# Query and key split into two float32r parts, with two heads in the two row halves of TensorE's array

**Profile.** One profiled execution on the slowest core, in us unless ns is written; L12 is line 12 of the kernel. 1 busy time (PEld: TensorE's weight loads), 2 busy tenths in 40 slices (PEclk: granted clock), 3 DMA queues, 4 the chain that ended last, 5 costly groups with the idle time before them and its releaser, 6 DMA issues. The chain is left out here.

```text
span 4510.4 us, 76203 instructions
## 1 busy us (share of the span) xinstructions
PE 3818.2 (85%) x22040; PEld 1756.6 (39%) x22040; DVE 3099.4 (69%) x7130; ACT 2104.7 (47%) x2661; POOL 831.5 (18%) x775
## 2 busy tenths in 40 slices
PE   2389889889888899679638999999999999998597
PEld 1144444444444444346422333333333333332364
DVE  5366656666666666667347888788788888885773
ACT  3044434444444444444223666566566566667442
POOL 2211111111111111046310111111111111110454
PEclk6599999999999999889857999999999999999798
DMA  4433333333333333023234333333333333330134
GB/s 147 83 56 57 60 60 68 64 59 57 60 60 63 56 56 56 20 71 97 70 99 63 60 59 60 55 58 56 57 56 56 57 56 56 56 56 20 56 117 126
DMA packets 204831, 293.07 MB, mean 65 GB/s; under 512 B 38948, under 2 KB 148392, under 8 KB 198312
## 3 DMA queue, kind: packets, MB, share of 16 engines
q1 hardware_dynamic: 192168, 254.75, 29.7%
q0 software_dynamic: 12288, 33.57, 2.6%
HBM read 185.97 MB, written 100.67 MB: 64 GB/s over the span
## 5 line engine op out<-in xcount | busy, mean ns | idle before, releaser
L901 DVE TENSOR_REDUCE b_part_max<-b_ps_m 128x1 f32<-128x512 f32 x2048 | 1284.2, 681 | 230.0 <-PE b_ps_m L751 222.5
L847 ACT ACTIVATE b_pt<-b_ps_s 128x1024 f32<-128x1024 f32 x1024 | 990.4, 1023 | 510.5 <-PE b_ps_s L809 510.0
L901 DVE TENSOR_REDUCE a_part_max<-a_ps_m 128x1 f32<-128x512 f32 (+3 forms) x1536 | 767.4, 548 | 236.4 <-PE a_ps_m L751 130.3
L847 ACT ACTIVATE a_pt<-a_ps_s 128x1024 f32<-128x1024 f32 (+3 forms) x768 | 601.4, 808 | 607.8 <-PE a_ps_s L812 375.0
L751 PE MATMUL b_ps_m<-b_kst,b_qst 96*128 96x512 bf16 x2048 | 703.1, 392 | 58.2 <-DVE b_part_max L901 33.1
L809 PE MATMUL b_ps_s<-b_qst,b_kst 99*128 99x512 bf16 x2048 | 612.6, 383 | 28.2 <-ACT b_pt L847 11.7
L826 PE MATMUL b_ps_c<-b_pt,b_v 128*32 128x512 f32 x4096 | 545.9, 605 | 1.0 <-ACT b_pt L847 1.0
L751 PE MATMUL a_ps_m<-a_kst,a_qst 96*128 96x512 bf16 (+3 forms) x1536 | 480.6, 346 | 60.4 <-DMA a_kst<-a_k_scratch 23.8
L809 PE MATMUL a_ps_s<-a_qst,a_kst 99*128 99x512 bf16 (+3 forms) x1536 | 434.5, 346 | 86.1 <-DMA a_qst<-a_mparts 60.2
L751 PEld LDWEIGHTS b_ps_m<-b_kst,b_qst 96*128 96x128 bf16 x2048 | 170.7, 97 | 668.8 <-DVE b_part_max L901 447.1
L826 PE MATMUL a_ps_c<-a_pt,a_v 128*32 128x512 f32 (+3 forms) x3072 | 328.7, 500 | 0.0
(11 more groups left out here) (181 smaller groups left out, 4424.7 us busy)
## 6 DMA issues: line engine op xcount, KB each, us to landing
a_qst<-a_q_scratch SPq DMA_DIRECT2D x192, 128.0 KB, 5.6
a_kst<-a_k_scratch SPq DMA_DIRECT2D x192, 128.0 KB, 5.9
b_qst<-b_q_scratch SPq DMA_DIRECT2D x192, 128.0 KB, 5.7
b_kst<-b_k_scratch SPq DMA_DIRECT2D x192, 128.0 KB, 6.0
ht_scratch<-n_hts SPq DMA_DIRECT2D x16, 1024.0 KB, 3.9
a_ht<-ht_scratch SPq DMA_DIRECT2D x16, 1024.0 KB, 4.9
b_ht<-ht_scratch SPq DMA_DIRECT2D x16, 1024.0 KB, 4.9
a_q_scratch<-a_parts SPq DMA_DIRECT2D x96, 128.0 KB, 2.4
```

Of the source, the lines that this page charges most:

```text
L847: nc.scalar.activation(pt[:, kt % 2, 2 * hp:2 * hp + 2, lo:HALF], ps_s[:, hp, :, lo:HALF], ACT.Exp).then_inc(S["exp_done"], 1)
L901: nc.vector.tensor_reduce(part_max[:, js % 2, h, i, c:c + 1], o[:, 0:keys], AX_X, ALU.max).then_inc(done, 1)
```

**Timings so far.**

| what | us |
|---|---|
| median of 3 runs | 4513.04 |
| span of the profiled execution (its own time is 4510.37) | 4510.4 |
| TensorE (PE) busy, x22040 | 3818.2 (85%) |
| VectorE (DVE) busy | 3099.4 (69%) |
| ScalarE (ACT) busy | 2104.7 (47%) |
| GpSimd (POOL) busy | 831.5 (18%) |
| L901, maxima of attention b, VectorE | 1284.2 |
| L751 and L809, scores of attention b, TensorE | 703.1 and 612.6 |
| L751 and L809, scores of attention a, TensorE | 480.6 and 434.5 |

**Task.**

```python
# attention a
Q = (x @ wq.T + bq).reshape(b, l, h, hd).transpose(0, 2, 1, 3)
K = (x @ wk.T + bk).reshape(b, l, h, hd).transpose(0, 2, 1, 3)
V = (x @ wv.T + bv).reshape(b, l, h, hd).transpose(0, 2, 1, 3)
scores = jnp.einsum('bhqd,bhkd->bhqk', Q, K) / scale
scores = jnp.where(causal[None, None], -1000000000.0, scores)
head_gates = jnp.einsum('bp,bph->bh', policy_w, gates)      # two small softmaxes of the mean token
scores = scores * head_gates[:, :, None, None]
out = jnp.einsum('bhqk,bhkd->bhqd', jax.nn.softmax(scores, axis=-1), V)
out = out.transpose(0, 2, 1, 3).reshape(b, l, d) @ wo.T + bo
# attention b
scores = jnp.einsum('bnqd,bnkd->bnqk', q, k) / jnp.sqrt(jnp.float32(h))
ctx = jnp.einsum('bnqk,bnkd->bnqd', jax.nn.softmax(scores, axis=-1), v)
```

**Modification.** Query and key become two parts each, kept in four bytes and read by TensorE as float32r. Three products of parts remain, 48 rows, and two rows for the maximum, so a head takes 50 of 64 rows; two heads lie in rows 0 to 63 and 64 to 127 of the array. The maxima are taken in an order that alternates between the two halves. A causal mask that was one 128-row bf16 matmul becomes two of 64 rows. The parts are split on GpSimd (two operations for each of query and key, none on VectorE), as is the maximum, which is then turned as two parts and copied out of PSUM by ScalarE instead of four VectorE operations. The weave has other weights.

```diff
-PARTS = 3
-PRODUCTS = [(0, 0), (0, 1), (1, 0), (1, 1), (0, 2), (2, 0)]
+PARTS = 2
+PRODUCTS = [(0, 0), (0, 1), (1, 0)]
 KS = HD * len(PRODUCTS)
+ROWS = P // 2
...
-SHIFT_AT = 6
+SHIFT_AT = 10
...
-COST = {"smax": 3, "project": 6, "values": 4, "ctx": 4, "masked": 3, "turn": 3, "out": 3, "shift": 3,
-        "split_hi": 3, "split_mid": 3, "combine": 1}
+COST = {"smax": 3, "project": 2, "values": 3, "ctx": 3, "masked": 2, "turn": 1, "out": 3, "shift": 1,
+        "combine": 1}
+
+def maxima_order(causal, j):
+    return [(j % 4, s, hp, i, c) for hp in range(2) for i in range(TH)
+            for c in range(1 if causal and j % 2 == 0 else 2) for s in range(2)]
...
-        parts = sb("parts", [P, 2, PARTS, L], BF16)
-        qst = sb("qst", [KS + PARTS, 3, 2, QH, HALF], BF16)
-        kst = sb("kst", [KS + PARTS, 3, QH, L], BF16)
+        hi = sb("hi", [P, 2, L])
+        qst = sb("qst", [P, 3, 2, 2, HALF])
+        kst = sb("kst", [P, 3, 2, L])
...
+            def q_rows(s, rows, buf, f, hp, at, n):
+                return qst[s * ROWS:s * ROWS + rows, buf, f, hp, at:at + n].bitcast(F32R)
+            def k_rows(s, rows, buf, hp, at, n):
+                return kst[s * ROWS:s * ROWS + rows, buf, hp, at:at + n].bitcast(F32R)
+            def block_mask(o, s, block2):
+                rows = slice(s * ROWS, (s + 1) * ROWS)
+                nc.tensor.matmul(o, C.ident2[rows, 0, :], block2[rows, 0, :], start=False, stop=False)
+                return nc.tensor.matmul(o, C.ident2[rows, 1, :], block2[rows, 1, :], start=False, stop=True)
...
-                    mm = nc.tensor.matmul(o[:, 0:keys], qst[0:KS, b3, t // TH, h, i * P:(i + 1) * P],
-                                          kst[0:KS, b3, h, c * HALF:c * HALF + keys], start=True, stop=not diagonal)
+                    mm = nc.tensor.matmul(o[:, 0:keys], q_rows(s, KS, b3, t // TH, hp, i * P, P),
+                                          k_rows(s, KS, b3, hp, c * HALF, keys), start=True, stop=not diagonal)
...
-                        for hh in range(2):
-                            h = 2 * hp + hh
-                            o = ps_s[:, hp, hh, :]
-                            mm = nc.tensor.matmul(o[:, lo:HALF], kst[:, b3, h, kt * P:(kt + 1) * P],
-                                                  qst[:, b3, j % 2, h, lo:HALF], start=True, stop=not diagonal)
-                            if diagonal:
-                                mm = nc.tensor.matmul(o[:, lo:lo + P], C.identb[:], C.block_kq[:],
-                                                      start=False, stop=True)
+                        for s in range(2):
+                            mm = nc.tensor.matmul(ps_s[:, hp, s, lo:HALF],
+                                                  k_rows(s, KS + PARTS, b3, hp, kt * P, P),
+                                                  q_rows(s, KS + PARTS, b3, j % 2, hp, lo, HALF - lo),
+                                                  start=True, stop=not diagonal)
+                        if diagonal:
+                            for s in range(2):
+                                mm = block_mask(ps_s[:, hp, s, lo:lo + P], s, C.block2_kq)
...
-                    link(nc.vector.tensor_copy(mp[:, 0, :], src))
-                    nc.vector.tensor_tensor(mrest[:], src, mp[:, 0, :], ALU.subtract).then_inc(done, 1)
...
-                    link(nc.vector.tensor_copy(mp[:, 1, :], mrest[:]))
-                    nc.vector.tensor_tensor(mp[:, 2, :], mrest[:], mp[:, 1, :], ALU.subtract).then_inc(S["parts_ready"], 1)
...
-                    nc.vector.tensor_copy(parts[:, arg, 0, :], q32[:, arg, :]).then_inc(S["split_hi"], 1)
...
-                    nc.vector.tensor_copy(parts[:, arg, 1, :], q32[:, arg, :]).then_inc(S["split_mid"], 1)
...
             def split(up):
                 for qk in range(2):
+                    pool.wait_ge(S["act_read"], projected(up, qk))
...
+                    nc.gpsimd.tensor_copy(hi[:, qk, :].bitcast(F32R), q32[:, qk, :]).then_inc(S["split_hi"], 1)
                     pool.wait_ge(S["split_hi"], up * 2 + qk + 1)
...
+                    nc.gpsimd.tensor_tensor(q32[:, qk, :], q32[:, qk, :], hi[:, qk, :],
                                             ALU.subtract).then_inc(S["split_lo"], 1)
+
+            def split_shift(p, j):
+                g = p * 4 + j
+                pool.wait_ge(S["maxima"], g + 1)
...
+                nc.gpsimd.tensor_copy(nsplit[:, j % 2, :, 0, :].bitcast(F32R), both).then_inc(S["shift_hi"], 1)
+                pool.wait_ge(S["shift_hi"], g + 1)
+                nc.gpsimd.tensor_tensor(nsplit[:, j % 2, :, 1, :], both, nsplit[:, j % 2, :, 0, :],
+                                        ALU.subtract).then_inc(S["shift_split"], 1)
```

More of the change, by code:

```diff
@@ L14 @@
 F32 = mybir.dt.float32
+F32R = mybir.dt.float32r
 BF16 = mybir.dt.bfloat16
@@ L195, in constants_phase @@
 def constants_phase(nc, sem, C, dram):
-    loaded, made, step = sem("c_loaded"), sem("c_made"), sem("c_step")
+    loaded, made, step, halved = sem("c_loaded"), sem("c_made"), sem("c_step"), sem("c_halved")
     with nc.Block() as block:
@@ L210, in _ @@
                 sp.dma_start(dst, src, allow_slow_non_contiguous=True).then_inc(loaded, 16)
+            sp.wait_ge(step, 6)
+            halves = [(C.ident2, C.identb), (C.block2_qk, C.block_qk), (C.block2_kq, C.block_kq)]
+            for dst, src in halves:
+                for s in range(2):
+                    for half in range(2):
+                        sp.dma_start(dst[s * ROWS:(s + 1) * ROWS, half, :],
+                                     src[half * ROWS:(half + 1) * ROWS, :]).then_inc(halved, 16)
+            sp.wait_ge(halved, 16 * 4 * len(halves))
             sp.wait_ge(loaded, 16 * len(loads))
@@ L383, in halfstep @@
     if not (last and j >= 2):
[L384 to L387, removed]
+        before += [("bank", "smax", x, "dve") for x in maxima_order(causal, smax_j)]
     extra = []
@@ L394, in halfstep @@
         for qk in range(2):
-            extra += [("bank", "project", (qk, 0), "act"), ("bank", "project", (qk, 1), "act"),
-                      ("step", "split_hi", qk, "dve"), ("step", "split_mid", qk, "dve")]
+            extra += [("bank", "project", (qk, 0), "act"), ("bank", "project", (qk, 1), "act")]
     if not last and j == 1:
@@ L402, in halfstep @@
     if not (last and j == 3):
-        before.insert(min(SHIFT_AT, len(before)), ("bank", "shift", (j + 1) % 4, "dve"))
+        before.insert(min(SHIFT_AT, len(before)), ("bank", "shift", (j + 1) % 4, "act"))
     n, m = len(before), len(extra)
@@ L445, in __init__ @@
         self.causal = causal
-        proj = [("bank", "project", (qk, h), "act") if h < 2 else
-                ("step", "split_hi" if h == 2 else "split_mid", qk, "dve") for qk in range(2) for h in range(4)]
+        proj = [("bank", "project", (qk, h), "act") for qk in range(2) for h in range(2)]
         vals = [("bank", "values", 0, "dve"), ("bank", "values", 1, "dve")]
-        smax = [("bank", "smax", (j, h, i, c), "dve") for j in range(2) for h in range(QH) for i in range(TH)
-                for c in range(1 if causal and j == 0 else 2)]
+        smax = [("bank", "smax", x, "dve") for j in range(2) for x in maxima_order(causal, j)]
         shift = [("step", "combine", 0, "dve")] + ([("step", "weight", 0, "act")] if causal else []) + [
-            ("bank", "shift", 0, "dve")]
+            ("bank", "shift", 0, "act")]
         self.parts = {"start": [proj + vals + smax + shift]}
@@ L651, in write_parts @@
             def write_parts(u):
[L652 to L659, removed]
+                for qk, scratch in enumerate((q_dram, k_dram)):
+                    until(S["split_lo"], u * 2 + qk + 1)
+                    for c, half in enumerate((hi, q32)):
+                        sp.dma_start(scratch[u, c], half[:, qk, :]).then_inc(S["scratch_out"], 16)
@@ L672, in load_stack @@
-                until(S["stack_in"], (q + 1) * 2 * 16 * len(PRODUCTS))
+                quad = u * 2 + n
+                buf = quad % 3
+                for s in range(2):
+                    heads = slice(n * 64 + s * 32, n * 64 + (s + 1) * 32)
+                    for r, (cq, ck) in enumerate(PRODUCTS):
+                        rows = slice(s * ROWS + r * HD, s * ROWS + (r + 1) * HD)
+                        for f in range(2):
+                            src = q_dram[u, cq, heads, f * HALF:(f + 1) * HALF]
+                            sp.dma_start(qst[rows, buf, f], src.rearrange("(h d) q -> d h q", h=2)).then_inc(
+                                S["stack_in"], 16)
+                        src = k_dram[u, ck, heads, :]
+                        sp.dma_start(kst[rows, buf], src.rearrange("(h d) q -> d h q", h=2)).then_inc(
+                            S["stack_in"], 16)
@@ L674, in shift_rows @@
+                until(S["stack_in"], (quad + 1) * 16 * STACKS)
             def shift_rows(u, j):
                 g = u * 4 + j
[L676 to L681, removed]
```

(41 more changed lines are left out.)

111 lines of the change are left out of this document (48 added, 63 removed).

**After the run.** The edit cost 1.2% of the run time.

The changed kernel took 4567.7 us, the median of 4 runs (4561.16 to 4572.4), against 4513.15 us before: a ratio of 1.0117, 95% interval 1.0103 to 1.0131. It is slower by 1.2%. The prediction was 4240 us, with a range of 3980 to 4700: the measured time lies in the range, but on the other side of the kernel before.

What follows compares the result with a forecast made beforehand. TensorE was taken to bound both attentions, with VectorE the next floor. Savings of 225 us in b and 60 us in a gave 4513 - 285 = 4228, stated as 4240 us, with 8 in 10 between 3980 and 4700.

Steps and rivals of the forecast that it cites:

- the gain of 285 us in the sum: Whole kernel: 225 us saved in attention b plus 60 us in attention a, taken off 4513 us.
- Float32r streams at the rate of bf16: Score matmuls: float32r assumed to stream as fast as bf16, four bytes read once; nothing in the trace showed it.
- Two heads in the two halves run at once: Score matmuls: a unit's two, in different halves and banks, overlap; 16 x 0.22 = 3.5 us per half step of b.
- The weight loads: Float32r score matmuls: no cost for loads in the sum; loads not hidden appeared only in the case for the other side.
- VectorE is the next floor, at 21 us of a half step: Attention b: VectorE's 22.8 us per half step lose about 1.8 us, leaving 21; b put at 24.5 us with imperfect weaving.
- TensorE bounds both attentions: Attentions a and b: TensorE busy 1505.7 of 1700 us in a, 1653.7 of 1750 in b, hardly waiting for anyone.
- The 3.5 us for each half step of b: Attention b: 3.5 us off each 28 us half step, 225 us over 64 half steps.
- The 1 us for each half step of a: Attention a: fewer, shorter units and more masks, so 1 us off about 26.5 us per half step, 60 us.
- Twice as many masks: Attention a: twice as many mask matmuls, one reason its gain was put at only 1 us per half step.
- GpSimd and ScalarE take over the splits at no cost: Work moved to GpSimd and ScalarE: costs nothing on the path, as they have 11 to 14% and 42 to 60%.
- The rival that was named: Score matmuls: float32r at half rate or slower, or loads exposed without overlap, up to 5,900 us; slower overall given 0.26.
- Its milder form: Attention b: half rate with only pairs overlapping fully; maxima add about 7 us, near 5,200 us; slower overall given 0.26.

**Why the prediction was wrong.**

The main cause of the measured slowdown is TensorE's clock. The change reads 48 or 50 rows of each half of the array where one matmul had read 96 or 99, and the clock was granted at 1.2 GHz for 284 us of attention a instead of 192 and for 121 us of attention b instead of 65. A kernel equal to the changed one but for two memsets and constant probabilities took 4586.9 us, with 287 and 132 us at 1.2 GHz; the same kernel reading all 64 rows of each half took 4537.2 us, with 210 and 67 us. Those 49.7 us, for the same instructions in the same order, are most of the 54.6 us that the change lost.

The clock explains the sign, not the size of the miss. The forecast was 328 us too low (4240 against 4567.7 us), and the clock is about 50 of them. The rest is that the gain of 285 us in the sum did not come: with all 64 rows read, and so with the clock nearly as before, a took 1671 us against 1646 before the change and b 1720 against 1748, 25 us lost and 28 gained. The steps that failed are the 3.5 and 1 us taken off each half step of b and a (a half step is 4 heads and 512 queries; each attention has 64, and in b two of four hold no projections), the float32r weight loads and the clock, both put at nothing in the sum, and VectorE's busy time taken as a floor that the kernel would reach.

Point by point:

- **Float32r streams at the rate of bf16: nearly right.** The prediction assumed it without a row. Matmuls of 512 columns follow each other 232 ns apart in the mean, 218 in bf16.
- **Two heads in the two halves run at once: right.** Of 7,168 score matmuls 2,190 start within 30 ns of the one before. With both heads in the same half the kernel took 5225.3 us, and a half step of b at full clock 26.4 us instead of 24.15. The Trainium skill, page "TensorE: Matmul & The Clock Gate", part 3, has matmuls in different row groups run at once, with starts about 4 ns apart; by that rule the trace agrees, the second of a pair starts 3 to 4 ns later.
- **The weight loads: the step that was missing.** The sum took float32r as free otherwise. With the whole array used for each matmul and float32r kept, a half step of b at full clock took 26.0 us where bf16 took 24.0, with TensorE busy for 25.73 of them. The loads take 190 ns instead of 97. Between score matmuls float32r costs about 14 ns each; behind the value products, eight times in a half step, the second score matmul starts 110 ns later than in bf16; 48 x 0.014 and 8 x 0.11 make 1.5 of the 2 us. That the load, and not another trait of float32r, is what shows there is argued from these sizes; no run changed the load alone. So pairing won back only what float32r had cost. The same page of the Trainium skill, in "Weight-path perf modes", says that the fast weight load is on when the number of weights is 128 and the input is not FP32. The two loads, 97 and 190 ns for the same 128 columns, agree, with float32r on the side of FP32 (a plain float32 load of 128 columns takes 191 ns in the same trace).
- **VectorE is the next floor, at 21 us of a half step: wrong in kind.** Its busy time did fall, from 21.8 to 21.0 us in a half step of b without projections, but the half step went from 23.97 to 24.15 us, because a matmul into one of three banks waits in the fixed order for VectorE to free it and holds up the units behind it. With each maximum over half of the columns, three of the changed kernel's four half steps of b lost 1.3 to 2.3 us at full clock, those of the kernel before 0.2 to 0.5 us; the fourth, with query and key projections, lost 1.5 and 1.4 us. So TensorE had been the limit of those three, and after the change it is this loop of banks. An engine's summed busy time was read as a floor, though it waits and makes others wait before it is full.
- **TensorE bounds both attentions: right for most of b, not for a.** The kernel before with each maximum over half of the columns took 4405.2 us, and 57 of its 109 us went in a.
- **The 3.5 us for each half step of b: mis-sized.** It became 0 for two of the four half steps (23.97 to 24.15 us at full clock), 0 for the one with value projections (28.10 in both) and 2.1 us for the one with query and key projections (33.3 to 31.2 us): 1.7 us for a pair of 8 heads instead of 14. The mean of 28 us hid this: half of the half steps took 24.0 us, and 3.5 us off them would be 20.5 us, under VectorE's own 21. The lower clock took most of the 1.7 us back (b went from 1748 to 1742 us).
- **The 1 us for each half step of a: wrong in sign.** a went from 1646 to 1701 us. Some 30 of these 55 us are the clock: where only the rows read differ, each us at 1.2 GHz cost about 0.35 us, and a has 92 us more of it (an estimate from these two). The rest, some 25 us, is not: at full clock the half step of a with value projections took 30.2 us against 29.2, and the short one without projections 14.7 against 13.8. With the whole array for each matmul, float32r kept and one mask matmul instead of two, the same two took 31.7 and 15.4 us: float32r costs time here too, and the pairs win back only a part.
- **Twice as many masks: not settled.** Leaving out one of the two mask matmuls gave 11 us in all and 8 us in a, while the time at 1.2 GHz in a rose by 98 us. At 0.35 us for each, an unchanged clock would have made it some 40 us (an estimate), so the masks may be a good part of what a lost at full clock.
- **GpSimd and ScalarE take over the splits at no cost: not contradicted.** GpSimd is busy for 14 and 11% of a and b, against 15 and 11% before. The new weights of the weave were no loss either: with those of before the kernel took 4585.3 us.
- **The rival that was named** (float32r at half rate, or loads that are not hidden and no overlap) was half of what happened: the loads were partly exposed, but the halves did overlap, so it came to 2 us in a half step and not to 13. (Its milder form, 7 us more in each half step of b and near 5,200 us, doesn't add up as written: 64 x 7 us on 4513 make 4961.) The clock, which decided the sign, was in neither.

What stays open: how rows, gaps and pairs add up in the clock. Only the two kernels that differ in nothing but the rows read isolate the rows; the change itself, both heads in one half and the whole array point the same way but differ in more. In b the changed kernel's clock fell 15 times, twelve of them with no pause of TensorE over 0.82 us in the 5 us before; with all 64 rows read it fell three times, each soon after a pause of 2.1 to 2.9 us. The stretch around one fall in attention a of the changed kernel; the columns are the window and its length, busy time and count of TensorE, its weight loads, VectorE, ScalarE and GpSimd, the granted clock as a share of 2.4 GHz, DMA share and GB/s:

```profile
500.00:513.80 13.80, 12.53 (x139) 8.37 (x143) 8.67 (x24) 6.19 (x11) 4.21 (x10) 1.00 0.55 115
513.80:527.50 13.70, 10.12 (x56) 6.83 (x53) 4.59 (x12) 4.75 (x7) 0.42 (x2) 0.50 0.02 4
527.50:541.00 13.50, 12.74 (x106) 6.52 (x104) 9.49 (x18) 6.83 (x9) 0.00 (x0) 1.00 0.01 2
```

TensorE was busy for 12.53 of 13.8 us before the clock fell to 0.50, and in the last 8 us no two starts were more than 0.81 us apart; before the change 30 of 33 falls in a had a pause of 1.6 to 4.2 us in the 5 us before them.

**What to carry to other kernels.**

A matmul that uses fewer rows of the array is not free of cost even if its columns stream as fast: look at the granted clock before and after, and where rows are left over, reading them (with zeros) can be worth more than it costs, here 49.7 us. (The kernel measured here leaves the probabilities at 1, and its maxima also see the rows of the last shift; a kernel for use must keep these out.) Weigh a four-byte operand by its weight load (190 against 97 ns here), above all where the stream starts again behind other work. Take a gain off the kinds of step that there are and not off their mean. And before counting on a faster engine, lighten its neighbour in a trial: if that alone moves the time, the gain will end in the neighbour's waits.

**What the hardware showed that was not expected.**

- The granted clock went with how much of the array is read and not only with how long TensorE is busy: 210 and 67 us at 1.2 GHz in a and b with 64 rows of each half read, 287 and 132 us with 48 or 50. With TensorE busy 98 to 99% of the time but only one half of the rows read by the scores, it stood at 1.2 GHz for 581 of 1981 and 535 of 2077 us; with all rows read, for 107 of 1677 and 57 of 1826 us.
- Leaving work out can lower the clock: without half of the mask matmuls, 382 us of attention a ran at 1.2 GHz instead of 284.
- In the changed kernel the value products of b mostly started 415 to 435 ns behind the last score matmul (366 of 410 cases at full clock). The 16 cases of about 325 ns all stood behind two that had started together, so it is not the pair that adds the time. With both heads in one half it was 327 ns, with the whole array 326 ns. What makes the difference was not looked for.
- The turned maximum behind a score matmul in a row half mostly started 316 to 328 ns behind it, 229 ns when the scores used the whole array. The Trainium skill, page "TensorEngine Tiling (Array Packing)", section "Key Properties", says that a change of the tiling mode drains TensorE; these 95 ns or so agree. The change from row halves to the four column groups, 327 against 326 ns with both heads in one half, shows nothing of it.
